# Moving two mask conversions and one GpSimd step within the tile loop of a fused two-layer graph attention kernel

## The chip, the core and the metric

The kernel runs on one core of a Trainium2 chip. The metric is the device time in microseconds (us) of one execution. The kernel before takes 1496.66 us (median of 3 runs, 1495.69 to 1496.94).

Engine names follow the profile: PE is TensorE's matmul stream (PEld its weight loads), DVE is VectorE, ACT is ScalarE, POOL is GpSimd, SP is SyncE, which here only issues DMAs.

## The reference

Two graph attention layers over N = 6144 nodes with 128 features, each followed by a residual and a layer norm. `adj` is a 6144 x 6144 int32 matrix (144 MB), read once.

```python
# layer 0: scores from x, the adjacency as a mask, softmax, mix the rows of `input`
anchor_adj = jnp.einsum('md,de,ne->mn', x, weight, input)
scores = jnp.where(adj > 0, anchor_adj, NEG_PAD)
atten = jax.nn.softmax(scores / 0.07, axis=1)
x = _layernorm(x + atten @ input)
# layer 1: scores s1[i] + s2[j], same adjacency
Wh = x @ W
e = jax.nn.leaky_relu((Wh @ a1)[:, None] + (Wh @ a2)[None, :], negative_slope=0.2)
att = jax.nn.softmax(jnp.where(adj > 0, e, NEG_INF), axis=1)
x = _layernorm(x + jax.nn.elu(att @ Wh))
```

## The kernel before

Every engine has its own instruction stream, written out in program order and held together by semaphores: a `wait_ge` stops that engine's whole stream until the count is there.

Layer 0 is the first stage (about 1011 us of the 1495). It goes over 48 tiles of 128 rows. A tile has 12 chunks of 512 columns. The program is a loop of steps: step t of all engines holds 12 chunk slots c = 0 to 11, and in slot c:

- PE turns (transposes, L551) chunk c - 3 of tile t - 1 (for c below 3: chunk c + 9 of tile t - 2; three chunks of a tile go through a DMA transpose instead, so slots 3 to 5 turn nothing). Then it makes the scores of chunk c of tile t (three matmuls, L562 to L564), and then multiplies an older turned chunk with the values (L527 and L529, "attend").
- ACT copies the turned chunk out of PSUM as the fp16 high part `pT_hi` (L705), and takes the exponential of a chunk of tile t - 1 (L716).
- DVE does, in this order within a slot: for odd c, the masked sum and running maximum of two chunks of scores (L856, "pair" k = c // 2); the low part `pT_lo` of the turned chunk (L865); at some slots a mask conversion `make_mask` (L829); `xT_low` in slot 5; the small softmax and layer norm steps of tile t - 2 (L883 to L907); `x1_all` (L910) in slot 0; the row maximum and the exponent's bias (L915, L919) in slot 11.

The int32 adjacency of a tile comes in four quarters of 1536 columns. `make_mask(t, q)` converts quarter q of tile t to a bf16 mask `neg_mask` (0 or a huge negative number). It waits for the quarter's DMA (`adj_in`), for the pairs of tile t - 1 that still read the old mask (`masked`), and for POOL's packing of the old mask (`edges_set`). Quarters 0 and 1 of tile t + 1 are made in step t, in slots 6 and 8; quarters 2 and 3 of tile t in slots 0 and 2 of step t. `make_edges` on POOL (L394) packs a mask to bytes, and SP stores them in DRAM for layer 1.

POOL's order in step t (`tile_rstd`) is: edges of quarter 2, `score_cols` (L405 to L411), edges of quarter 3, `moved_low` (L417, 3.1 us), edges (t + 1, 0), edges (t + 1, 1), and then the reciprocal square root `rstd` (L435), which waits for the variance that DVE makes in slot 10 (`ve_set`). `x1_all` on DVE waits for it.

Two PSUM banks (NPT = 2) hold turned chunks. PE may turn the n-th chunk only when DVE has made `pT_lo` of the chunk n - 2 (`after(pe, pT_lo_set, n + 1 - NPT)`). So the turning in slot 1 waits for the `pT_lo` of slot 11 of the step before.

SP loads a quarter of `adj` for the next tile as soon as `mask_set` says that its buffer is read, and then waits for and stores the edges of the same quarter, in the order q = 0 to 3. Layer 1 (the second stage) uses none of the functions that the change touches, and begins when the first stage has ended.

Of the kernel before, what the change touches and what calls it, by code (L numbers as in the profile page):

```python
# [36 lines left out]
def build(nc, x, adj, inp, w0, w1, a1, a2, edge_rows, out):  # L37
    N, D = x.shape
    NB = N // P
# [15 lines left out]
    with ExitStack() as ctx:  # L55
# [88 lines left out]
        def pairs_of(q):  # L144
            return ((q + 1) * QC + 1) // 2
# [100 lines left out]
        def after(eng, s, count):  # L246

            if not isinstance(count, int) or count > 0:
                eng.wait_ge(s, count)

        def x_step(known):

            return 10 if known == 0 else 5
# [24 lines left out]
        def tiles(eng, body):  # L278

            for t in range(NB + 3):  # L280
                body(t, t % 2, t)

        def scores_of(known):
            return known is None or known < NB
# [7 lines left out]
        def ends_tile(known):  # L292
            return 2 <= known < NB + 2
# [79 lines left out]
        def _(pool):  # L373
# [16 lines left out]
            def make_edges(t, q):  # L390

                after(pool, edges_out[q], 16 * t)
                pool.wait_ge(mask_set, QUARTERS * t + q + 1)
                nc.gpsimd.tensor_scalar(edge_bytes[:, q, :], neg_mask[:, q, :], 1.0 / MASK_BIG, 1.0, ALU.mult,  # L394
                                        ALU.add).then_inc(edges_set, 1)
# [4 lines left out]
            def score_cols(j):  # L400
                pool.wait_ge(x1_set, j + 1)
                x1 = x1_all[:, j, :]
                pool.wait_ge(wa_copied, 1)
                after(pool, s_set, j)
                nc.gpsimd.tensor_tensor(s_prod[:], x1.rearrange("p (a d) -> p a d", a=1).to_broadcast([P, 2, P]), wa_rep[:],  # L405
                                        ALU.mult).then_inc(s_prod_set, 1)
                if j == 0:
                    nc.gpsimd.tensor_copy(x1_total[:], x1).then_inc(total_set, 1)
                else:
                    pool.wait_ge(total_set, j)  # L410
                    nc.gpsimd.tensor_tensor(x1_total[:], x1_total[:], x1, ALU.add).then_inc(total_set, 1)  # L411

            def moved_low(tile):
                pool.wait_ge(moved_hi_set, tile + 1)
                if tile >= 1:
                    pool.wait_ge(movedT_in[(tile - 1) % 2], movedT_loads(tile - 1))
                nc.gpsimd.tensor_tensor(moved_lo[:], rows[:, tile % 2 * N:tile % 2 * N + MOVED * CHUNK], moved_hi[:],  # L417
                                        ALU.subtract).then_inc(moved_lo_set, 1)

            def tile_rstd(t, par, known):  # L420
                ahead = t < NB - 1
                if t < NB:
                    make_edges(t, 2)
                if t >= 3:
                    score_cols(t - 3)
                if t < NB:
                    make_edges(t, 3)
                if 1 <= t <= NB:
                    moved_low(t - 1)
                if ahead:  # L430
                    make_edges(t + 1, 0)
                    make_edges(t + 1, 1)
                if ends_tile(known):
                    pool.wait_ge(ve_set, t - 1)
                    nc.gpsimd.tensor_tensor(small[:, 4:5], small[:, 3:4], consts[:, 0:1], ALU.pow).then_inc(rstd_set, 1)  # L435

            tiles(pool, tile_rstd)

            def low_part(g, n):
# [359 lines left out]
        def _(dve):  # L799
# [23 lines left out]
            def make_mask(t, q, known):  # L823

                dve.wait_ge(adj_in[q], 16 * (t + 1))

                after(dve, masked, PAIRS * (t - 1) + pairs_of(q) if known != 0 else 0)
                after(dve, edges_set, QUARTERS * (t - 1) + q + 1 if known != 0 else 0)
                nc.vector.tensor_scalar(neg_mask[:, q, :], adj_sb[:, q, :], 0.0, -MASK_BIG, ALU.is_le,  # L829
                                        ALU.mult).then_inc(mask_set, 1)  # L830
# [6 lines left out]
            def tile_steps(t, par, known):  # L837
                for c in range(C):
# [29 lines left out]
                    if known == 0:  # L868
                        if c in (2, 5, 8):
                            make_mask(0, c // QC + 1, 0)  # L870
                        elif c >= C - 2:
                            make_mask(1, c - (C - 2), None)
                    else:
                        if c in (0, 2) and scores_of(known):
                            make_mask(t, 2 + c // 2, known)
                        if c in (6, 8) and (known is None or known < NB - 1):
                            make_mask(t + 1, (c - 6) // 2, None)
                    if c == x_step(known) and (known is None or known < NB - 1):
                        xT_low(t + 1, 1 - par)
                    if ends_tile(known):  # L880
# [31 lines left out]
                    if c == C - 1 and scores_of(known):  # L912
# [7 lines left out]
                                                ALU.add).then_inc(bias_set, 1)  # L920

            tiles(dve, tile_steps)

            dve.wait_ge(s_set, NB)
# [136 lines left out]
```

## Time and profile before

| | |
|---|---|
| median of 3 runs | 1496.66 us (1495.69 to 1496.94) |
| the profiled execution | 1496.94 us, span of its instructions 1495.2 us |
| PE busy | 1441.6 us, 96% of the span |
| DVE busy | 1330.0 us, 89% |
| ACT busy | 1064.7 us, 71% |
| POOL busy | 981.3 us, 66% |
| mean granted TensorE clock | 0.989 |
| DMA | 278.81 MB, mean 186 GB/s |

"Busy" is the share of the span in which an engine has an instruction under way. Busy shares average over both stages. In a timeline a row's second number is the duration of one instruction; DVE's instructions overlap by some 0.1 us, so what an instruction costs a full engine is the distance from its start to the next one's. A bracket at a row's end gives idle time before it and what ended that; small waits have no bracket.

### The profile page before, as it was taken

To read this page: it belongs to the slowest core of one execution; us is meant where nothing else is said; L and a number is where in the kernel's file an instruction comes from. 1 tells how busy PE (TensorE), PEld (TensorE's weight loads), DVE (VectorE), ACT (ScalarE), POOL (GpSimd) and SP (SyncE) were. 2 spreads that over 40 slices of the span, in tenths; PEclk is the share of its full clock that TensorE was granted. 3 is DMA by queue.
4 is the path that set the end of the run, shared out by engine and by line. 5 is a ranking of instruction groups with operands and counts; after the bars stand their busy time and mean duration, and the time that the engine had idled before them with its cause. 6 is when DMAs were issued, how large, how long until landed. Compare 5 with 4: busy or idle time off the path is not lost.

```text
span 1495.2 us, 28253 instructions
## 1 busy us (share of the span) xinstructions
PE 1441.6 (96%) x9853; PEld 1031.1 (69%) x9853; DVE 1330.0 (89%) x2303; ACT 1064.7 (71%) x2327; POOL 981.3 (66%) x628
## 2 busy tenths in 40 slices
PE   6799999999999999999999999997999999999996
PEld 3477777777777777777777777774566666666664
DVE  6999999999999999999999999967779797979794
ACT  3488888888888888888888888877745454646463
POOL 6445555555555555555555555537999999999995
PEclk9899999999999999999999999998999999999998
DMA  7798888888989888889988888753324443434420
GB/s 232 239 254 243 231 254 247 247 229 253 258 237 240 252 243 249 238 241 259 250 228 252 244 253 231 198 112 88 88 66 99 85 99 85 97 86 91 93 57 14
DMA packets 378749, 278.81 MB, mean 186 GB/s; under 512 B 307696, under 2 KB 354032, under 8 KB 378608
## 3 DMA queue, kind: packets, MB, share of 16 engines
q1 hardware_dynamic: 378608, 277.01, 68.9%
q8 instruction: 79, 1.29, 0.3%
q14 instruction: 62, 0.51, 0.1%
HBM read 160.56 MB, written 40.89 MB: 135 GB/s over the span
## 4 chain that ended last, share of the span: by engine, by line
PE 89%; DVE 4%; POOL 3%; issue 2%; ACT 1%; DMA 0%; SPq 0%; ACTq 0%; DVEq 0%; POOLq 0%
PE ps L527 16%; PE ps L551 13%; PE ps L611 11%; PE ps L604 10%; PE ps L529 8%; PE ps L564 8%; PE ps L563 8%; PE ps L562 8%; PE ps L588 5%; POOL p_lo L448 2%; DVE vals L815 1%; PE ps L622 1%; DVE neg_mask L829 1%; DVE rows L856 1%; ACT rows L716 0%
## 5 line engine op out<-in xcount | busy, mean ns | idle before, releaser
L394 POOL TENSOR_SCALAR edges<-neg_mask 128x1536 uint8<-128x1536 bf16 x192 | 283.9, 1479 | 334.3 <-DVE neg_mask L829 334.2
L716 ACT ACTIVATE rows<-rows,exp_bias 128x512 f32<-128x512 f32 x576 | 415.1, 721 | 42.5 <-DVE exp_bias L919 42.5
L448 POOL TENSOR_TENSOR p_lo<-p,p_hi 128x1024 fp32r<-128x1024 f32 x180 | 424.7, 2396 | 13.3 <-PE ps L588 7.7
L946 DVE SCALAR_TENSOR_TENSOR p<-ps,e_col,edgesT 128x1024 f32<-128x1024 f32 x288 | 349.0, 1277 | 62.1 <-PE ps L581 37.5
L856 DVE CUSTOM_DVE_ANT_0 rows<-ps,neg_mask 128x1024 f32<-128x1024 f32 x288 | 351.1, 1219 | 34.4 <-PE ps L564 27.6
L705 ACT CAST pT_hi<-ps 128x512 f16<-128x512 f32 x432 | 251.6, 582 | 133.1 <-PE ps L551 124.8
L527 PE MATMUL ps<-vals,pT_hi 128*128 128x256 f16 x1728 | 332.0, 273 | 1.2 <-ACT att L698 0.8
L745 ACT CAST p_hi<-p 128x1024 fp32r<-128x1024 f32 x180 | 185.1, 1047 | 176.6 <-DVE p L946 174.4
L529 PE MATMUL ps<-vals,pT_lo 128*128 128x128 f16 x1728 | 308.9, 219 | 0.0
L865 DVE TENSOR_TENSOR pT_lo<-ps,pT_hi 128x512 f16<-128x512 f32 x432 | 287.8, 684 | 17.7 <-ACT pT_hi L705 17.7
L551 PE MATMUL ps<-ident,rows 128*128 128x128 f32 x1728 | 263.5, 275 | 5.1 <-DVE pT_lo L865 4.1
L562 PE MATMUL ps<-zT,xT_hi 128*128 128x512 f16 x576 | 219.6, 381 | 5.9 <-DVE vals L815 4.2
L829 DVE TENSOR_SCALAR neg_mask<-adj_sb 128x1536 bf16<-128x1536 int32 x192 | 219.7, 1144 | 0.1
L563 PE MATMUL ps<-zT,xT_hi 128*128 128x512 f16 x576 | 219.5, 381 | 0.0
L564 PE MATMUL ps<-zT,xT_lo 128*128 128x512 f16 x576 | 219.3, 381 | 0.0
L527 PEld LDWEIGHTS ps<-vals,pT_hi 128*128 128x128 f16 x1728 | 169.3, 98 | 66.2 <-DVE pT_lo L865 1.9
L611 PE MATMUL ps<-p,vals 128*128 128x512 f32 x432 | 204.5, 596 | 0.0
L529 PEld LDWEIGHTS ps<-vals,pT_lo 128*128 128x128 f16 x1728 | 169.3, 98 | 49.6 <-issue 0.3
L551 PEld LDWEIGHTS ps<-ident,rows 128*128 128x128 f32 x1728 | 184.7, 142 | 16.6 <-issue 3.8
L604 PE MATMUL ps<-p_hi,vals_hi 128*128 128x512 f32 x360 | 157.8, 519 | 6.7 <-POOL vals_lo L444 4.1
L417 POOL TENSOR_TENSOR moved_lo<-rows,moved_hi 128x1536 f16<-128x1536 f32 x48 | 149.4, 3113 | 6.5 <-ACT moved_hi L710 2.7
L611 PEld LDWEIGHTS ps<-p,vals 128*128 128x128 f32 x432 | 81.5, 190 | 60.7 <-issue 52.4
(108 smaller groups left out, 1730.7 us busy)
## 6 DMA issues: line engine op xcount, KB each, us to landing
adj_sb<-adj SPq DMA_DIRECT2D x192, 768.0 KB, 5.3
edge_rows<-edges SPq DMA_DIRECT2D x192, 192.0 KB, 4.8
rows<-inp SPq DMA_DIRECT2D x4, 768.0 KB, 9.4
xq<-x SPq DMA_DIRECT2D x48, 64.0 KB, 2.6
xr<-x SPq DMA_DIRECT2D x48, 64.0 KB, 1.9
out<-y_w SPq DMA_DIRECT2D x5, 512.0 KB, 3.6
movedT<-moved_hi SPq DMA_TRANSPOSE x48, 5.4
movedT<-moved_lo SPq DMA_TRANSPOSE x48, 4.1
```

Of the source, the lines that this page charges most:

```text
L448: nc.gpsimd.tensor_tensor(p1_lo[:, m % LO_SLOTS, :], p1[:, (NB * g + n) % P_SLOTS, :], p1_hi[:, m % HI_SLOTS, :].bitcast(F32), ALU.subtrac ...
L527: nc.tensor.matmul(acc, p_hi, vals[:, jb, :], start=(bc == MOVED and b == 0), stop=False, skip_group_check=True)
L529: mm = nc.tensor.matmul(acc[:, P:2 * P], p_lo, vals[:, jb, 0:P], start=False, stop=(bc == MOVED - 1 and b == BPC - 1), skip_group_check=True)
L551: mm = nc.tensor.transpose(ps[:, PT0 + n % NPT, b * P:(b + 1) * P], rows[:, pb * N + bc * CHUNK + b * P:pb * N + bc * CHUNK + (b + 1) * P] ...
L562: nc.tensor.matmul(scores_bank(c), xT_hi[:, par, :], zT[:, 0, cols], start=True, stop=False)
L563: nc.tensor.matmul(scores_bank(c), xT_hi[:, par, :], zT[:, 1, cols], start=False, stop=False)
L564: nc.tensor.matmul(scores_bank(c), xT_lo[:, par, :], zT[:, 0, cols], start=False, stop=True).then_inc(scored, 1)
L604: mm = nc.tensor.matmul(acc_half(g % 2, i), v[:, k, :], p1_hi[:, m % HI_SLOTS, i * CHUNK:(i + 1) * CHUNK], start=(n == 0 and v is vals1_hi ...
L611: mm = nc.tensor.matmul(acc_half(g % 2, i), vals1[:, n, :], p1[:, (NB * g + n) % P_SLOTS, i * CHUNK:(i + 1) * CHUNK], start=(n == 0), stop ...
L716: nc.scalar.activation(row_chunk(1 - par, c), row_chunk(1 - par, c), ACT.Exp, bias=exp_bias[:, 1 - par:2 - par], scale=EXP_SCALE, accum_ou ...
L856: nc.vector.tensor_tensor_reduce(row_pair(par, k), scores_pair(k), neg_mask_row[:, 2 * k * CHUNK:2 * (k + 1) * CHUNK], 1.0, -3.0e38, ALU.a ...
L946: nc.vector.scalar_tensor_tensor(out=p1[:, (NB * g + n) % P_SLOTS, :], in0=ps[:, R_ROW:R_ROW + 2, :].rearrange("p b w -> p (b w)"), scalar ...
```

## The change

In `tile_steps` on DVE, for every step but the first, `make_mask(t + 1, 0)` goes from slot 6 to slot 4, and `make_mask(t + 1, 1)` from slot 8 to slot 10. In `tile_rstd` on POOL, `rstd` now stands between the edges of quarters 0 and 1 of tile t + 1. No instruction is added or removed, and SP's, PE's and ACT's streams are as before.

```diff
@@ tile_rstd, GpSimd @@
                 if ahead:
                     make_edges(t + 1, 0)
-                    make_edges(t + 1, 1)
                 if ends_tile(known):
                     pool.wait_ge(ve_set, t - 1)
                     nc.gpsimd.tensor_tensor(small[:, 4:5], small[:, 3:4], consts[:, 0:1], ALU.pow).then_inc(rstd_set, 1)
+                if ahead:
+                    make_edges(t + 1, 1)
@@ tile_steps, VectorE @@
                         if c in (0, 2) and scores_of(known):
                             make_mask(t, 2 + c // 2, known)
-                        if c in (6, 8) and (known is None or known < NB - 1):
-                            make_mask(t + 1, (c - 6) // 2, None)
+                        if c in (4, 10) and (known is None or known < NB - 1):
+                            make_mask(t + 1, c // 10, None)
```

The change adds a line, so lines from L434 on count one higher in the kernel after.

Place 1: DVE's stream from slot 9 to slot 11 of a step in mid-loop (`xr` is the residual row block, `small` holds per-row scalars, L856 is the pair, L865 `pT_lo`). Before:

```order
L898 SCALAR_TENSOR_TENSOR xr<-att,small,xr 128x128 [waits u1_set]
L865 TENSOR_TENSOR pT_lo<-ps,pT_hi 128x512 [waits pT_hi_set]
L902 BN_STATS stats<-xr 128x6 [waits u_set]
L904 BN_AGGR moments<-stats 128x2 [waits stats_set]
L907 TENSOR_SCALAR small<-moments 128x1 [waits moments_set]
L856 ISA rows,part_max<-ps,neg_mask 128x1024 [waits scored,turned,mask_set]
L856 ISA part_max 128x1
L865 TENSOR_TENSOR pT_lo<-ps,pT_hi 128x512 [waits pT_hi_set]
```

The same place of the kernel after, on DVE:

```order
L899 SCALAR_TENSOR_TENSOR xr<-att,small,xr 128x128 [waits u1_set]
L866 TENSOR_TENSOR pT_lo<-ps,pT_hi 128x512 [waits pT_hi_set]
L830 TENSOR_SCALAR neg_mask<-adj_sb 128x1536 [waits edges_set,masked,adj_in1]
L903 BN_STATS stats<-xr 128x6 [waits u_set]
L905 BN_AGGR moments<-stats 128x2 [waits stats_set]
L908 TENSOR_SCALAR small<-moments 128x1 [waits moments_set]
L857 ISA rows,part_max<-ps,neg_mask 128x1024 [waits scored,turned,mask_set]
L857 ISA part_max 128x1
L866 TENSOR_TENSOR pT_lo<-ps,pT_hi 128x512 [waits pT_hi_set]
```

The mask of quarter 1 now stands between the `pT_lo` of slot 10 and the variance, ahead of the last pair and of the `pT_lo` of slot 11.

Place 2: DVE's stream from slot 3 to slot 5 (L883 and L885 are the softmax sum and its reciprocal). Before:

```order
L856 ISA rows,part_max<-ps,neg_mask 128x1024 [waits turned,scored,moved_lo_set,mask_set]
L856 ISA part_max 128x1
L883 TENSOR_REDUCE small<-part_sum 128x1
L885 RECIPROCAL small<-small 128x1 [waits sum_set]
L856 ISA rows,part_max<-ps,neg_mask 128x1024 [waits scored,turned,mask_set]
L856 ISA part_max 128x1
L820 SCALAR_TENSOR_TENSOR xT_lo<-ps,xT_hi 128x128 [waits xT_hi_set]
```

And after:

```order
L857 ISA rows,part_max<-ps,neg_mask 128x1024 [waits turned,scored,moved_lo_set,mask_set]
L857 ISA part_max 128x1
L884 TENSOR_REDUCE small<-part_sum 128x1
L886 RECIPROCAL small<-small 128x1 [waits sum_set]
L830 TENSOR_SCALAR neg_mask<-adj_sb 128x1536 [waits edges_set,masked,adj_in0]
L857 ISA rows,part_max<-ps,neg_mask 128x1024 [waits scored,turned,mask_set]
L857 ISA part_max 128x1
```

The mask of quarter 0 now stands ahead of the pair of slot 5 instead of the pair of slot 7.

Place 3: POOL's stream over one step (L417 is `moved_low`). Before:

```order
L394 TENSOR_SCALAR edges<-neg_mask 128x1536 [waits mask_set,edges_out3]
L417 TENSOR_TENSOR moved_lo<-rows,moved_hi 128x1536 [waits movedT_in1,moved_hi_set]
L394 TENSOR_SCALAR edges<-neg_mask 128x1536 [waits mask_set,edges_out0]
L394 TENSOR_SCALAR edges<-neg_mask 128x1536 [waits mask_set,edges_out1]
L435 TENSOR_TENSOR small<-small,consts 128x1 [waits ve_set]
L394 TENSOR_SCALAR edges<-neg_mask 128x1536 [waits mask_set,edges_out2]
```

And after:

```order
L394 TENSOR_SCALAR edges<-neg_mask 128x1536 [waits mask_set,edges_out3]
L417 TENSOR_TENSOR moved_lo<-rows,moved_hi 128x1536 [waits movedT_in1,moved_hi_set]
L394 TENSOR_SCALAR edges<-neg_mask 128x1536 [waits mask_set,edges_out0]
L434 TENSOR_TENSOR small<-small,consts 128x1 [waits ve_set]
L394 TENSOR_SCALAR edges<-neg_mask 128x1536 [waits mask_set,edges_out1]
L394 TENSOR_SCALAR edges<-neg_mask 128x1536 [waits mask_set,edges_out2]
```

The edges of quarter 1 now come behind `rstd`.

## Rows read from the trace of the kernel before

**Rows 1.** Busy us of PE, PEld, DVE, ACT, POOL in a stretch; granted clock, DMA share, GB/s
```profile
597.27:617.17 19.90, 19.90 (x171) 14.89 (x170) 18.93 (x38) 16.39 (x41) 10.70 (x9) 1.00 0.84 241
...
997.00:1011.00 14.00, 11.08 (x121) 9.89 (x120) 8.20 (x22) 8.14 (x23) 1.70 (x3) 1.00 1.09 206
```

**Rows 2.** Waits of PE from 80 to 960 us: who waited for whom, total us, times, longest
```profile
PE ps L551 <- DVE pT_lo L865: 0.3, 1, 0.3
```

**Rows 3.** Timeline of PE: start us, us, line, operation, count
```profile
91.24 0.63 PE L551 MATMUL ps<-ident,rows 128*128 128x128 f32 x4
...
603.22 0.38 PE L564 MATMUL ps<-zT,xT_lo 128*128 128x512 f16 x1
...
605.85 0.61 PE L551 MATMUL ps<-ident,rows 128*128 128x128 f32 x4
...
607.60 0.61 PE L551 MATMUL ps<-ident,rows 128*128 128x128 f32 x4
...
609.45 0.63 PE L551 MATMUL ps<-ident,rows 128*128 128x128 f32 x4
...
967.71 0.63 PE L551 MATMUL ps<-ident,rows 128*128 128x128 f32 x4
```

**Rows 4.** Timeline of DVE, slot 8 of a step to slot 0 of the next
```profile
602.70 0.95 DVE L829 TENSOR_SCALAR neg_mask<-adj_sb 128x1536 bf16<-128x1536 int32 x1
603.78 1.23 DVE L856 CUSTOM_DVE_ANT_0 rows<-ps,neg_mask 128x1024 f32<-128x1024 f32 x1
...
606.18 0.68 DVE L865 TENSOR_TENSOR pT_lo<-ps,pT_hi 128x512 f16<-128x512 f32 x1
606.78 0.28 DVE L902 BATCH_NORM_STATS2 stats<-xr 128x6 f32<-128x128 f32 x1
...
608.61 0.69 DVE L865 TENSOR_TENSOR pT_lo<-ps,pT_hi 128x512 f16<-128x512 f32 x1
...
610.07 0.95 DVE L829 TENSOR_SCALAR neg_mask<-adj_sb 128x1536 bf16<-128x1536 int32 x1
610.93 0.34 DVE L910 TENSOR_SCALAR x_all<-xr,moments,small 128x128 f32<-128x128 f32 x1
```

**Rows 5.** Timelines of PE and DVE, one step in which DVE was late
```profile
408.21 0.61 PE L551 MATMUL ps<-ident,rows 128*128 128x128 f32 x4
...
408.42 1.23 DVE L856 CUSTOM_DVE_ANT_0 rows<-ps,neg_mask 128x1024 f32<-128x1024 f32 x1 [0.34 <-issue]
...
410.40 0.63 PE L551 MATMUL ps<-ident,rows 128*128 128x128 f32 x4 [0.28 <-DVE pT_lo L865]
```

**Rows 6.** Timeline of DVE, slots 3 to 5
```profile
615.94 0.17 DVE L885 RECIPROCAL small<-small 128x1 f32<-128x1 f32 x1
616.57 1.23 DVE L856 CUSTOM_DVE_ANT_0 rows<-ps,neg_mask 128x1024 f32<-128x1024 f32 x1 [0.46 <-PE ps L564]
```

**Rows 7.** Timeline of POOL around it, and its rstd step of slot 10
```profile
607.55 0.55 POOL L435 TENSOR_TENSOR small<-small,consts 128x1 f32<-128x1 f32 x1 [2.28 <-DVE small L907]
...
614.85 1.47 POOL L394 TENSOR_SCALAR edges<-neg_mask 128x1536 uint8<-128x1536 bf16 x1 [0.98 <-DVE neg_mask L829]
616.40 3.11 POOL L417 TENSOR_TENSOR moved_lo<-rows,moved_hi 128x1536 f16<-128x1536 f32 x1
```

**Rows 8.** Timelines of POOL and DVE early in the kernel
```profile
22.36 4.51 POOL L386 TENSOR_SCALAR vals<-rows 128x1536 f16<-128x1536 f32 x1 [0.42 <-DMA rows<-inp]
...
26.58 1.11 DVE L829 TENSOR_SCALAR neg_mask<-adj_sb 128x1536 bf16<-128x1536 int32 x1
...
26.96 2.06 POOL L394 TENSOR_SCALAR edges<-neg_mask 128x1536 uint8<-128x1536 bf16 x1
...
58.14 2.63 DVE L829 TENSOR_SCALAR neg_mask<-adj_sb 128x1536 bf16<-128x1536 int32 x1
```

**Rows 9.** Timeline of PE after that last mask
```profile
62.67 0.76 PE L551 MATMUL ps<-ident,rows 128*128 128x128 f32 x4 [2.37 <-DVE pT_lo L865]
```

**Rows 10.** DMA issues of the page: KB each, median us to landing
```profile
adj_sb<-adj SPq DMA_DIRECT2D x192, 768.0 KB, 5.3
```

## The prediction

> **What bounds the kernel now.** I read the busy time of single stretches first, because the page's shares average over two stages. One tile period of the first stage lasts 19.90 us, and in it PE is busy 19.90 of 19.90 us at granted clock 1.00, DVE 18.93, ACT 16.39, POOL 10.70 [rows 1]. PE sets the time of the stage, and DVE has less than 1 us per tile in hand. Freeing DVE, POOL or a DMA therefore gives next to nothing; the question is only whether the moved work makes PE wait.
>
> The table of waits is read next, and it misleads: from 80 to 960 us it gives PE one wait for `pT_lo`, of 0.3 us [rows 2]. The start times tell more. The turnings (L551) of slots 11 and 0 start at 605.85 and 607.60, one slot of 1.75 us apart; that of slot 1 starts at 609.45, after 1.85 us, and takes 0.63 where the others take 0.61 [rows 3]. About 0.1 us is missing, too small for a bracket. By the code that turning waits for the `pT_lo` of slot 11. DVE has it done at 608.61 + 0.69 = 609.30 [rows 4], 0.15 ahead of PE's start. So DVE is already the one that comes last at this place, once in each step from 91.24 to 967.71 [rows 3], which is (967.71 - 91.24) / 19.90 = 44 periods, 45 places.
>
> One step shows what DVE's lateness costs there. DVE's pair of slot 11 stood 0.34 us for "issue"; PE's turning of slot 1 came 410.40 - 408.21 = 2.19 us after that of slot 0 instead of 1.85, so all of the 0.34 us reached PE [rows 5].
>
> **The change, part by part.** No instruction is added or removed. Four things move.
>
> (a) Quarter 1's mask goes from slot 8 to slot 10, behind the `pT_lo` at 606.18 and ahead of the variance at 606.78 [rows 4]. What decides is the run of DVE work from the pair of slot 9 (603.78) to the `pT_lo` of slot 11 (609.30). It holds no bracket of idle time. Can the run start earlier, now that the mask ahead of it is gone? The mask ends at 602.70 + 0.95 = 603.65, and the pair starts 0.13 later, where DVE's next instruction otherwise starts 0.09 before the end of a mask (610.93 against 610.07 + 0.95) [rows 4]. So the pair waits for its scores, whose last matmul starts at 603.22 and takes 0.38 [rows 3]. It could gain at most 603.78 - 603.60 = 0.18; I take nothing. The inserted mask costs a full engine 610.93 - 610.07 = 0.86 us, with POOL idle, as it is in slot 10: POOL waits 2.28 us there for the variance [rows 4, 7]. Hence `pT_lo` of slot 11 is done 0.86 us later, and PE, which waits for it now, waits 0.86 longer. The bounds are 0.86 - 0.18 = 0.68 and the mask's whole 0.95. Behind PE's stall every engine stands to the others as before, so nothing gives it back.
>
> Which steps: the mask in slot 10 of steps 2 to 46 hits slot 1 of steps 3 to 47, the 45 places counted above. In step 1 there is no variance yet. 45 x 0.86 = 38.7 us (30.6 to 42.8).
>
> (b) Quarter 0's mask goes from slot 6 to slot 4, behind the reciprocal, which starts at 615.94 and ends at 616.11 [rows 6]. POOL packs quarter 3 until 614.85 + 1.47 = 616.32 and starts `moved_low` at 616.40 [rows 7]. Early in the kernel the trace shows such a meeting: a mask starts at 26.58 while POOL works until 22.36 + 4.51 = 26.87, and ends at 27.69, 0.82 after POOL; POOL's next instruction, begun at 26.96, takes 2.06 instead of 1.47 [rows 7, 8]. So a mask stands still until POOL's instruction is done, and then POOL's next one stands. Here the mask would end at 616.32 + 0.82 = 617.14, the pair of slot 5 start at 617.05 instead of 616.57, and `moved_low` end some 0.7 late. The 0.48 us is covered: slots 6 and 7 lose a mask of at least 0.86, and PE's next need of DVE, the `pT_lo` of slot 6, is two slots (3.5 us) off. `moved_low` only feeds transposes used in the next step. I take 0; without that cover it would be 0.48 x 45 = 22 us.
>
> The Trainium skill's page "SBUF — State Buffer", section "Who interferes with whom", says that a VectorE operation in a two-port mode and a GpSimd operation exclude each other for a whole instruction, whoever issues first. By that rule the mask waits 0.2 us for the packing, as the sum above has it. The 26.58 row agrees [rows 8].
>
> (c) In step 1 PE waited 2.37 us for `pT_lo`, behind a mask of slot 6 that took 2.63 us beside `moved_low` [rows 8, 9]. Moved to slot 4 it meets the shorter packing instead. The gain lies between 0 and 2.37; I take the middle, 1.2 us.
>
> (d) On POOL `rstd` now comes ahead of the packing of quarter 1. POOL's stream blocks at that wait until the variance, now 0.86 late, then takes 0.55 for it [rows 7] and 1.47 for the packing. That ends near 607.55 + 0.86 + 0.55 + 0.1 + 1.47 = 610.53, before DVE's mask of slot 0 (610.07 + 0.86 = 610.93) and long before `x1_all` needs anything. Behind POOL's wait only the packing is queued, and behind that SP's store, the `xr` load and quarter 2's load. That load goes out when the mask of slot 0 is done, as now. Quarter 1's own load goes out some 4 us later than now; it lands in 5.3 us (median) [rows 10] and is used a tile later. Cost 0; if a load did come late, its delay would show in full on DVE, but there are 10 us of cover.
>
> Sum: 38.7 - 1.2 = +37.5 us on the profiled execution's 1496.94 us, 1534.4. That execution stands 0.3 above the median of the runs, so I forecast 1534.2. The case's own bounds are 30.6 - 2.4 = 28.2 and 42.8: 1525 to 1539.
>
> **The rivals.** First, `moved_low` wins the meeting of (b) in every tile. For it: it is next in POOL's stream and DVE has not begun. Against: at 26.96 the waiting mask came first. The mask would then last until 616.40 + 3.11 + 0.82 = 620.33. The only row for such a length is that of step 1, where 2.63 us of mask made 2.37 us of wait for PE; with some 2.4 us per tile, 45 x 2.4 = 108 on top: about 1642.
>
> Second, no change: DVE's 19.90 - 18.93 = 0.97 us of idle time per tile takes in the 0.86. For it: busy shares read that way, and the total work is the same. Against: 0.46 of it lies ahead of the pair of slot 5 [rows 6], and the run that PE waits for holds none. Time 1496.7.
>
> Third, faster: the mask leaves slot 8, the run of slots 9 to 11 starts earlier than the 0.86 that is put into it, and PE's wait of 0.1 us per tile goes, with the wait of step 1: 45 x 0.1 + 2.4 = 6.9, 1489.8. It decides from the point at which the pair of slot 9 can start before 602.92; its last matmul starts only at 603.22 [rows 3], so this needs my reading of the order of the waits to be wrong.
>
> A lower clock through PE's new gaps is no case of its own: from 997 to 1011 us PE is busy 11.08 of 14.00 us at granted clock 1.00 [rows 1], a larger idle share than 0.95 in 20.8.
>
> **Chances.** Forecast 84 in 100, first rival 6, no change 6, faster 4. A measurement of this kernel can tell 0.2%, 3 us, from no change. So faster 0.04, same 0.06, slower 0.90. The range is the forecast's own bounds, 1525 and 1539, with 1 us below and 3 us above for what one measurement can be off: 1524 to 1542. It leaves out the rivals, 16 in 100.
>
> **What would show it.** In the profile after, the tile period is 20.76 us instead of 19.90, with PE busy about 19.9 of it. PE's waits list L552 (turning) for `pT_lo` some 45 times with 0.8 to 0.95 us each, at slot 1. The masks in slot 4 take about 1.04 us, those in slot 10 about 0.95; none takes over 3. ACT's wait for the exponent's bias grows by 0.86 us per tile. The second stage keeps its length. The forecast is wrong if the turning of slot 1 still follows that of slot 0 by 1.85 us, or if PE waits in another slot: slot 8 would speak for the first rival.

## The result, and the profile after

| | before | after |
|---|---|---|
| median | 1496.8 us (4 runs, 1495.69 to 1497.08) | 1532.63 us (4 runs, 1532.19 to 1532.89) |
| ratio to before | | 1.0241, 95% interval 1.0223 to 1.0259 |
| profiled execution, span | 1496.94, 1495.2 us | 1532.11, 1530.3 us |
| PE busy | 1441.6 us, 96% | 1442.6 us, 94% |
| DVE busy | 1330.0 us, 89% | 1308.3 us, 85% |
| POOL busy | 981.3 us, 66% | 1009.0 us, 66% |

The change costs 35.8 us; the forecast was 37.5. DVE has less busy time than before and the kernel is slower. The work is the same, though: a mask that stands still behind a POOL instruction counts as busy. The sum of all mask durations falls from 219.6 to 201.3 us, which is 18.3 of DVE's 21.7 us, since the mask of slot 6 stood beside `moved_low` before. In the same way `moved_low`, which now stands behind the mask of slot 4, adds up to 176.4 us instead of 149.4, which is 27.0 of POOL's 27.7 us. Timeline of DVE in slot 6, before; `moved_low` runs until 616.40 + 3.11 = 619.51 there [rows 7]:

```profile
618.87 1.46 DVE L829 TENSOR_SCALAR neg_mask<-adj_sb 128x1536 bf16<-128x1536 int32 x1
```

Two tile periods of the kernel after, as the stretches of [rows 1] (busy us of PE, PEld, DVE, ACT, POOL, then granted clock, DMA share, GB/s):

```profile
628.95:649.72 20.77, 19.98 (x169) 14.89 (x170) 18.48 (x38) 16.39 (x40) 11.29 (x9) 1.00 0.86 237
649.72:670.49 20.77, 19.98 (x169) 14.89 (x170) 18.47 (x38) 16.39 (x40) 11.28 (x9) 1.00 0.90 235
```

The period is 20.77 us where it was 19.90, PE's busy time in it is the same, and the clock is full. PE's waits from 80 to 980 us (who waited for whom, total us, times, longest), which answer to [rows 2]:

```profile
PE ps L552 <- DVE pT_lo L866: 34.6, 43, 1.1
```

The wait that was too small for the table now fills it. The timeline of PE shows its place, against [rows 3]: the turnings of slots 11, 0 and 1.

```profile
645.26 0.61 PE L552 MATMUL ps<-ident,rows 128*128 128x128 f32 x4
647.01 0.61 PE L552 MATMUL ps<-ident,rows 128*128 128x128 f32 x4
649.72 0.63 PE L552 MATMUL ps<-ident,rows 128*128 128x128 f32 x4 [0.79 <-DVE pT_lo L866]
```

Slot 1 follows slot 0 by 2.71 us instead of 1.85, 0.86 more. The timeline of DVE on the same stretch, against [rows 4]:

```profile
643.19 1.22 DVE L857 CUSTOM_DVE_ANT_0 rows<-ps,neg_mask 128x1024 f32<-128x1024 f32 x1 [1.07 <-PE ps L565]
...
645.59 0.68 DVE L866 TENSOR_TENSOR pT_lo<-ps,pT_hi 128x512 f16<-128x512 f32 x1
646.19 0.95 DVE L830 TENSOR_SCALAR neg_mask<-adj_sb 128x1536 bf16<-128x1536 int32 x1
647.05 0.28 DVE L903 BATCH_NORM_STATS2 stats<-xr 128x6 f32<-128x128 f32 x1
...
648.89 0.69 DVE L866 TENSOR_TENSOR pT_lo<-ps,pT_hi 128x512 f16<-128x512 f32 x1
...
650.34 0.95 DVE L830 TENSOR_SCALAR neg_mask<-adj_sb 128x1536 bf16<-128x1536 int32 x1
```

DVE stands idle for 1.07 us ahead of the pair of slot 9, waiting for PE's scores, and is then 0.86 us late at the end of the run. That pair starts 645.26 - 643.19 = 2.07 us before PE's turning of slot 11, as it did before (605.85 - 603.78 [rows 3, 4]), so the run did not start earlier. The idle time that the old mask of slot 8 used lies ahead of the run; the mask was moved from there into the run, where there is none. DVE ends `pT_lo` at 649.58, and PE starts 0.14 us later; before it was 0.15.

How the mask of slot 4 meets POOL (timelines of DVE and POOL, against [rows 6, 7]):

```profile
655.12 1.47 POOL L394 TENSOR_SCALAR edges<-neg_mask 128x1536 uint8<-128x1536 bf16 x1 [0.98 <-DVE neg_mask L830]
...
656.32 1.08 DVE L830 TENSOR_SCALAR neg_mask<-adj_sb 128x1536 bf16<-128x1536 int32 x1
656.67 3.70 POOL L417 TENSOR_TENSOR moved_lo<-rows,moved_hi 128x1536 f16<-128x1536 f32 x1
657.33 1.21 DVE L857 CUSTOM_DVE_ANT_0 rows<-ps,neg_mask 128x1024 f32<-128x1024 f32 x1
```

The packing ends at 656.59, the mask 0.81 later at 657.40, and `moved_low`, begun at 656.67, takes 3.70 us instead of 3.11. The waiting mask comes first, and POOL's next instruction stands behind it. This is in line with the exclusion in the Trainium skill's page "SBUF — State Buffer", "Who interferes with whom".

**Where the 35.1 us between the two profiled spans lie.** The first and the last wait at slot 1, at 91.24 and 967.71 before [rows 3], are after (timeline of PE):

```profile
88.54 0.63 PE L552 MATMUL ps<-ident,rows 128*128 128x128 f32 x4 [0.80 <-DVE pT_lo L866]
...
1002.84 0.63 PE L552 MATMUL ps<-ident,rows 128*128 128x128 f32 x4 [0.80 <-DVE pT_lo L866]
```

The 44 periods between them take 914.30 instead of 876.47 us, 37.8 more or 0.86 each, and the first wait has 0.86 of its own. Against that stand 2.92 us that step 1 gained and 0.65 us by which the first turning came earlier (both measured on the turnings below). The change does nothing before that turning, and in the profiles of all kernels here, whatever their change, it starts between 54.66 and 56.03. From the last wait to the end it is 527.46 us, before 527.49. Sum: 37.83 + 0.86 - 2.92 - 0.65 - 0.03 = 35.1.

The first turnings of the kernel, which are those of step 1, before:

```profile
55.31 0.60 PE L551 MATMUL ps<-ident,rows 128*128 128x128 f32 x4
...
63.22 0.63 PE L562 MATMUL ps<-zT,xT_hi 128*128 128x512 f16 x1
...
65.78 0.93 PE L551 MATMUL ps<-ident,rows 128*128 128x128 f32 x4
...
69.61 0.61 PE L551 MATMUL ps<-ident,rows 128*128 128x128 f32 x4
```

and after:

```profile
54.66 0.60 PE L552 MATMUL ps<-ident,rows 128*128 128x128 f32 x4
...
59.01 0.63 PE L552 MATMUL ps<-ident,rows 128*128 128x128 f32 x4 [1.43 <-DVE pT_lo L866]
60.79 0.61 PE L552 MATMUL ps<-ident,rows 128*128 128x128 f32 x4
...
66.04 0.61 PE L552 MATMUL ps<-ident,rows 128*128 128x128 f32 x4
```

The first and the last row of each are the same two turnings, 14.30 us apart before and 11.38 after. Before, PE lost time not only at the turning with the bracket of [rows 9]: the next one comes 65.78 - 62.67 = 3.11 us later, the one behind it another 2.07, and neither has a bracket. After, the distances behind the one wait are 1.75 to 1.78 us.

What happened there before is in the durations: the score matmul at 63.22 took 0.63 us where such a matmul takes 0.38 [rows 3], and the turning at 65.78 took 0.93 instead of 0.61. The stretch from 63.50 to 66.00, in the form of [rows 1], gives the granted clock:

```profile
63.50:66.00 2.50, 2.50 (x13) 1.55 (x12) 1.63 (x2) 1.26 (x3) 1.47 (x1) 0.50 1.13 178
```

PE had been idle for the 2.37 us up to 62.67, with the clock still granted in full, and then worked at granted clock 0.50, the lower of the two levels (1.2 instead of 2.4 GHz), from some 0.4 us after it began again until about 66.4. In the kernel after, where PE's wait is 1.43 us, the granted clock is 1.00 all the way from 57.5 to 69 us. So of the 2.92 us some 1.2 lie ahead of the turning at 62.67, in a shorter wait, and 1.7 behind it, in the clock.

### The profile page after: what moved, and what is told of

The parts are those of the page before. It is cut to its first block, busy times and chain, and to the rows that moved or that the text cites. A ratio compares the mean times of both kernels' runs of the same rounds, so it can differ in the third digit from the quotient of the medians.

```text
span 1530.3 us, 28253 instructions
## 1 busy us (share of the span) xinstructions
PE 1442.6 (94%) x9853; PEld 1030.4 (67%) x9853; DVE 1308.3 (85%) x2303; ACT 1065.1 (70%) x2327; POOL 1009.0 (66%) x628
## 4 chain that ended last, share of the span: by engine, by line
PE 70%; DVE 16%; issue 6%; POOL 3%; ACT 1%; DVEq 0%; ACTq 0%; POOLq 0%
PE ps L612 11%; PE ps L528 11%; PE ps L605 10%; PE ps L552 9%; PE ps L565 6%; PE ps L564 6%; PE ps L563 6%; DVE pT_lo L866 6%; PE ps L530 5%; PE ps L589 5%; DVE rows L857 4%; DVE neg_mask L830 3%; POOL p_lo L449 2%; DVE xr L895 1%; PE ps L623 1%
## 5 line engine op out<-in xcount | busy, mean ns | idle before, releaser
L717 ACT ACTIVATE rows<-rows,exp_bias 128x512 f32<-128x512 f32 x576 | 415.2, 721 | 81.5 <-DVE exp_bias L920 81.5
L947 DVE SCALAR_TENSOR_TENSOR p<-ps,e_col,edgesT 128x1024 f32<-128x1024 f32 x288 | 349.0, 1276 | 62.2 <-PE ps L582 37.5
L434 POOL TENSOR_TENSOR small<-small,consts 128x1 f32<-128x1 f32 x48 | 26.6, 555 | 320.4 <-DVE small L908 320.4
L830 DVE TENSOR_SCALAR neg_mask<-adj_sb 128x1536 bf16<-128x1536 int32 x192 | 201.3, 1048 | 0.5 <-POOL edges L394 0.3
L417 POOL TENSOR_TENSOR moved_lo<-rows,moved_hi 128x1536 f16<-128x1536 f32 x48 | 176.4, 3675 | 6.5 <-ACT moved_hi L711 2.7
```

The costliest lines, as they stand in the source:

```text
L717: nc.scalar.activation(row_chunk(1 - par, c), row_chunk(1 - par, c), ACT.Exp, bias=exp_bias[:, 1 - par:2 - par], scale=EXP_SCALE, accum_ou ...
L947: nc.vector.scalar_tensor_tensor(out=p1[:, (NB * g + n) % P_SLOTS, :], in0=ps[:, R_ROW:R_ROW + 2, :].rearrange("p b w -> p (b w)"), scalar ...
```

## The experiments

My theory, the "run theory" of the expectations: DVE work costs time only where it stands between an event that PE gives DVE and an event that PE waits for, with no idle time of DVE in between. Here that is the run from the pair of slot 9 to `pT_lo` of slot 11, and there every inserted us costs a us. Rivals: the mask of quarter 0 carries a part; POOL's block at `rstd` does; DVE is so full that any late mask costs its time. Where an expectation speaks of the "lock", it means that a mask and a GpSimd instruction stand still for each other as at 26.58 [rows 8]. All kernels are the kernel before with the lines shown; only these three things are varied:

```diff
-                        if c in (6, 8) and (known is None or known < NB - 1):
-                            make_mask(t + 1, (c - 6) // 2, None)
+                        if c in (A, B) and (known is None or known < NB - 1):
+                            make_mask(t + 1, c // B, None)
```

A is the slot of quarter 0's mask, B that of quarter 1. "POOL new" is the change in `tile_rstd`, "POOL old" leaves it out. "Variance in slot 11" is

```diff
-                        if c == ATT_STEP + 2:
+                        if c == ATT_STEP + 3:
```

at both places where it stands (the batch norm statistics and `ve_set`), which puts these 0.68 us of DVE work behind the `pT_lo` of slot 11. In the table "slot 1 after slot 0" is the distance of the two turnings in mid-stage.

| kernel | A, B | POOL | variance | median us | ratio to before (95%) | slot 1 after slot 0 |
|---|---|---|---|---|---|---|
| m4_8 | 4, 8 | old | 10 | 1494.31 | 0.9987 (0.9978 to 0.9996) | 1.84 |
| pool_only | 6, 8 | new | 10 | 1496.5 | 0.9998 (0.9989 to 1.0007) | 1.84 |
| m4_8_var11 | 4, 8 | old | 11 | 1489.97 | 0.9954 (0.9942 to 0.9967) | 1.75 |
| m4_10_var11 | 4, 10 | new | 11 | 1562.91 | 1.0441 (1.0427 to 1.0456) | 2.02 |
| m4_10_var11_oldpool | 4, 10 | old | 11 | 1505.24 | 1.0068 (1.0049 to 1.0086) | 2.02 |
| m4_9 | 4, 9 | new | 10 | 1532.81 | 1.0242 (1.0226 to 1.0257) | 2.44 |
| m4_11 | 4, 11 | new | 10 | 1542.45 | 1.0306 (1.0291 to 1.0321) | 1.84 |
| m5_8 | 5, 8 | old | 10 | 1536.63 | 1.0267 (1.0252 to 1.0283) | 1.84 |
| m4_10_oldpool | 4, 10 | old | 10 | 1532.27 | 1.0242 (1.0225 to 1.0259) | 2.72 |
| m6_10 | 6, 10 | new | 10 | 1535.25 | 1.0260 (1.0245 to 1.0275) | 2.71 |

### Which of the three moves costs

m4_8, quarter 0's mask alone:

> The kernel before with quarter 0's mask moved from slot 6 to slot 4, quarter 1's left in slot 8, POOL as before. Run theory (only DVE work put between the pair of slot 9 and pT_lo of slot 11 costs, one for one): the tile period stays 19.90 us, PE's turning of slot 1 follows that of slot 0 by 1.85 us; step 1 alone gains some 2.9 us, so 1496.8 - 2.9 = 1493.9. Rival, the mask of quarter 0 costs a part of the 0.86 us per tile (it meets the packing and delays the pair of slot 5 by 0.48 us): period up to 20.38, up to 1515.

pool_only:

> Masks as before, only POOL's order changed: rstd ahead of the packing of quarter 1. Run theory: 1496.8 us, period 19.90, since the packing ends near 609.8 on the old time line and the mask of slot 0 starts at 610.07. Rival, the block of POOL at rstd is what delays DVE and PE: a good part of the 35.8 us shows here, 1510 to 1532.

m6_10, quarter 1's mask with POOL's new order:

> Only quarter 1's mask moved (slot 8 to 10), quarter 0's left in slot 6, POOL's new order. Run theory: the whole cost is here, 45 x 0.86 = 38.7 on 1496.8, 1535.5 us, without the gain of step 1. Rival, the mask of slot 4 carries part of the cost: clearly below 1532.

m4_10_oldpool, both masks without POOL's new order:

> The changed kernel's masks (slots 4 and 10) with POOL's old order. Run theory: POOL's order is of no effect here, 1532.6 us, period 20.77. The packing then comes right behind the mask of slot 10, ends near 608.9 on the old time line, and rstd follows. Rival, the two parts of the change belong together (rstd late behind the packing delays x1 and with it slot 0): above 1535.

The first is 2 us faster than before (2.9 expected), with 11.38 us in step 1 again where it was 14.30, so the gain of step 1 is the mask's own and no chance of one execution. The second changes nothing. The third costs 39 us by itself, the fourth the same 36 as the whole change. So all of the cost is quarter 1's mask, the small gain quarter 0's, and POOL's order has no effect with the variance in slot 10. The first two rivals fall; the third, that any late mask costs its time, is taken up with the variance in slot 11 below. PE's waits from 80 to 980 us in m4_10_oldpool:

```profile
PE ps L551 <- DVE pT_lo L865: 34.7, 43, 1.1
```

and in m6_10:

```profile
PE ps L552 <- DVE pT_lo L866: 34.6, 43, 1.1
```

### Is it the run, and to which instruction does it reach

m4_9, the mask one slot earlier, still inside:

> The changed kernel with quarter 1's mask in slot 9 instead of 10, still inside the run from the pair of slot 9 to pT_lo of slot 11. Run theory: as the changed kernel, period 20.77, 1532.6 us. Rival, the cost lies at the variance behind the mask (the small chain of slot 10 and rstd), and a mask ahead of it in slot 9 costs less: between 1497 and 1532.

This kernel is as slow as with the mask in slot 10, and the rival falls. The wait is only split over two turnings (timeline of PE, slots 11, 0 and 1):

```profile
604.92 0.61 PE L552 MATMUL ps<-ident,rows 128*128 128x128 f32 x4
606.94 0.63 PE L552 MATMUL ps<-ident,rows 128*128 128x128 f32 x4
609.38 0.63 PE L552 MATMUL ps<-ident,rows 128*128 128x128 f32 x4 [0.50 <-DVE pT_lo L866]
```

Slot 0 comes 2.02 and slot 1 another 2.44 us later: 0.27 + 0.69 = 0.96 over two slots of 1.75, against 0.96 in one place in the changed kernel. The mask in slot 9 also delays `pT_lo` of slot 10, for which the turning of slot 0 waits.

m4_8_var11, the same run made shorter:

> As m4_8, and the variance (three small DVE instructions, 0.68 us) goes from slot 10 to slot 11, behind pT_lo of slot 11. Run theory: PE's wait of 0.09 us per tile goes, the turning of slot 1 follows that of slot 0 by 1.75 us, period 19.81, 1493.9 - 45 x 0.09 = 1489.8 us, faster than both kernels. Rival, that 0.1 us belongs to something else (ACT or a restart of PE): period stays 19.90, 1493.9.

The kernel takes 1489.97 us, against 1489.8 expected. The turnings of slots 0, 1 and 2 are now evenly spaced (timeline of PE):

```profile
601.99 0.61 PE L551 MATMUL ps<-ident,rows 128*128 128x128 f32 x4
603.74 0.61 PE L551 MATMUL ps<-ident,rows 128*128 128x128 f32 x4
605.49 0.61 PE L551 MATMUL ps<-ident,rows 128*128 128x128 f32 x4
```

The period is 19.80 us. So the 0.1 us per tile in the kernel before was a wait for DVE, though the table of waits had it not; and this kernel is 0.46% faster than before.

### Taking 0.68 us out of the run of the changed kernel

> The changed kernel with the variance moved from slot 10 to slot 11, out of the run that gained the mask. Run theory: the run grows by 0.86 - 0.68 = 0.18 us instead of 0.86, period 20.08, 1532.6 - 45 x 0.68 = 1502.0 us. Rival, a mask in slot 10 costs its time wherever its neighbours stand, since DVE is full: 1532.6.

The kernel takes 1562.91 us, more than any other here: the expectation missed by 61 us, although slot 1 does follow slot 0 by the expected 2.02 us. The timelines of DVE, POOL and PE show why:

```profile
667.97 0.55 POOL L434 TENSOR_TENSOR small<-small,consts 128x1 f32<-128x1 f32 x1 [7.89 <-DVE small L908]
668.61 1.47 POOL L394 TENSOR_SCALAR edges<-neg_mask 128x1536 uint8<-128x1536 bf16 x1
...
668.65 2.24 DVE L830 TENSOR_SCALAR neg_mask<-adj_sb 128x1536 bf16<-128x1536 int32 x1
...
672.94 0.28 PE L528 MATMUL ps<-vals,pT_hi 128*128 128x256 f16 x1 [1.18 <-DVE pT_lo L866]
```

With the variance later, `rstd` is later, and with POOL's new order the packing behind it runs beside DVE's mask of slot 0. The mask then lasts until the packing's end at 670.08 and 0.81 more. DVE is late in slot 0, and PE waits in attend of slot 3, a place that none of my sums had: its turning of slot 6 follows that of slot 2 by 7.14 us instead of 5.79, and 45 x 1.35 = 61 us. The packing was what I had counted as free in part (d) of the prediction: in the changed kernel it ends at 648.47 + 1.47 = 649.94, 0.4 us ahead of the mask at 650.34 (timeline of POOL, after):

```profile
648.47 1.47 POOL L394 TENSOR_SCALAR edges<-neg_mask 128x1536 uint8<-128x1536 bf16 x1
```

The packing's record starts only 0.04 us before the mask's. That it goes first by so little isn't what decides the cost, as the first such step of m4_10_var11 shows (timelines of POOL and DVE):

```profile
90.05 3.85 POOL L394 TENSOR_SCALAR edges<-neg_mask 128x1536 uint8<-128x1536 bf16 x2
90.07 0.95 DVE L830 TENSOR_SCALAR neg_mask<-adj_sb 128x1536 bf16<-128x1536 int32 x1
90.94 1.49 DVE L911 TENSOR_SCALAR x_all<-xr,moments,small 128x128 f32<-128x128 f32 x1
```

There the mask went first and took its 0.95 us, but `x_all` behind it took 1.49 instead of 0.34, and PE's turning of slot 6 still came 97.63 - 90.62 = 7.01 us after that of slot 2. So what cost in this step was that the packing ran at all while DVE went through the mask and `x_all` of slot 0. The test is the same kernel with POOL's old order:

> As m4_10_var11 (masks in slots 4 and 10, variance in slot 11), but with POOL's old order: the packing of quarter 1 ahead of rstd. In m4_10_var11 the packing began at 668.61, 0.04 us before DVE's mask of slot 0 at 668.65, which then took 2.24 us instead of 0.95. Lock theory: with the old order the packing follows the mask of slot 10 at once and is done before slot 0, the mask of slot 0 takes 0.95 again, period 20.08, about 1502 us. Rival, the late variance itself costs (x1 waits for rstd): stays near 1563.

The kernel takes 1505.24 us, 58 us less by POOL's order alone. The mask of slot 0 is short again, and POOL packs ahead of `rstd` (timelines of POOL and DVE):

```profile
610.43 1.47 POOL L394 TENSOR_SCALAR edges<-neg_mask 128x1536 uint8<-128x1536 bf16 x1 [5.60 <-DVE neg_mask L829]
612.71 0.55 POOL L435 TENSOR_TENSOR small<-small,consts 128x1 f32<-128x1 f32 x1 [0.80 <-DVE small L907]
...
613.39 0.95 DVE L829 TENSOR_SCALAR neg_mask<-adj_sb 128x1536 bf16<-128x1536 int32 x1
```

Slot 1 follows slot 0 by 2.02 us: 1.75 + 0.09 + 0.86 - 0.68 = 2.02, as the run theory has it. The 3 us above the expectation are the turnings of slots 2 and 6, 5.86 us apart instead of 5.79. PE loses these 0.07 us at attend of slot 3, the place where it waited in m4_10_var11; what makes them was not tested. Against m4_8_var11, which differs only in the slot of quarter 1's mask, the period is 20.15 instead of 19.80 us: the mask in slot 10 costs 0.35 us per tile here and not its 0.86, so the third rival falls too. And the order on POOL, of no effect in the change as made, is worth 58 us when the variance stands one slot later.

### Meetings of a mask with POOL

m4_11, the mask outside the run but the packing then beside the next mask:

> The changed kernel with quarter 1's mask in slot 11, behind pT_lo of slot 11 and so outside the run. Run theory alone: slot 1's turning comes 1.85 us after slot 0's again, about 1494 us. With the lock: the packing of quarter 1 begins near 610.3 on the old time line and ends near 611.8, the mask of slot 0 (ready at 610.93) takes some 1.7 us more, pT_lo of slot 1 is done near 614.6 and PE wants it near 613.6 for attend in slot 3: a wait of about 1.1 us there, period 21.0, about 1544 us.

The kernel takes 1542.45 us, against 1544 expected. Slot 1 is back at 1.84 us, so the run's cost is gone; in its place stands a wait in attend. Timelines of POOL, DVE and PE:

```profile
635.78 1.47 POOL L394 TENSOR_SCALAR edges<-neg_mask 128x1536 uint8<-128x1536 bf16 x1 [2.22 <-DVE neg_mask L830]
...
636.39 1.68 DVE L830 TENSOR_SCALAR neg_mask<-adj_sb 128x1536 bf16<-128x1536 int32 x1
...
640.12 0.28 PE L528 MATMUL ps<-vals,pT_hi 128*128 128x256 f16 x1 [0.89 <-DVE pT_lo L866]
```

The packing ends at 637.25 and the mask at 638.07, again 0.82 later. PE's wait adds up to 38.1 us in 43 places, and its turning of slot 6 follows that of slot 2 by 6.85 us instead of 5.79, 1.06 more per tile. So a mask in slot 11 costs nothing through the run, but its packing costs through the meeting. A mask there without such a meeting was not run.

m5_8, quarter 0's mask under `moved_low`:

> The kernel before with quarter 0's mask in slot 5 (behind the pair) instead of 6. There it starts at 617.7 on the old time line, while moved_low holds POOL from 616.4 to 619.5. Lock theory: the mask takes 2.6 us in every tile, pT_lo of slot 6 is done at 621.3 instead of 618.9, PE wants it at 620.5 for the turning of slot 8: a wait of 0.93 us, period 20.83, about 1539 us. Rival, the mask and moved_low share the memory ports and both go a little slower: mask near 1.5 us, no wait, 1496.

Timelines of POOL, DVE and PE:

```profile
620.76 3.11 POOL L417 TENSOR_TENSOR moved_lo<-rows,moved_hi 128x1536 f16<-128x1536 f32 x1
...
622.07 2.61 DVE L829 TENSOR_SCALAR neg_mask<-adj_sb 128x1536 bf16<-128x1536 int32 x1
...
623.10 0.61 PE L551 MATMUL ps<-ident,rows 128*128 128x128 f32 x4
...
625.69 0.63 PE L551 MATMUL ps<-ident,rows 128*128 128x128 f32 x4 [0.67 <-DVE pT_lo L865]
```

The kernel takes 1536.63 us, against 1539 expected. The mask takes 2.61 us in nearly every tile, as expected, `moved_low` keeps its 3.11, and the turning of slot 8 comes 2.59 us after that of slot 7, 0.84 more than 1.75 (expected 0.93). The rival, that both share and slow a little, falls.

## Why the prediction was right, and where it was off

- **The bound.** PE sets the period, and the wait below the table's threshold is DVE's: shown by m4_8_var11, where it goes and the period falls to 19.80.
- **(a) The mask in the run, 45 x 0.86.** The period grew by 0.86, and m6_10 shows that this move alone does it. That PE passes on DVE's delay one for one, read from a single late step [rows 5], held in mid-stage throughout. The choice to take nothing for an earlier start of the run held too; the pair of slot 9 does wait for PE's scores (bracket of 1.07 us) and stands to PE as before (2.07 us).
- **The wait of ACT** for the exponent's bias went from 42.5 to 81.5 us in all, 0.87 per tile over 45, as said.
- **(b) The mask beside the packing, 0.** Held: 1.08 us instead of the 1.04 worked out, the mask before `moved_low`, and no wait of PE. m4_8 measures the move alone at no cost per tile.
- **(c) The gain of step 1.** This term missed, and with it its bounds: 1.2 us, 0 to 2.37, against 2.92 measured. I took the one bracket of [rows 9] for the whole loss. The step left out the clock: after that wait PE worked at granted clock 0.50, which has no bracket and shows only in the durations and distances, and about 1.7 of the 2.92 us are from there. The bracketed wait itself did not go; one of 1.43 us stayed. The prediction looked at the clock for PE's new gaps of 0.95 us, and rightly found no case there (granted clock 1.00 after), but not for the old gap of 2.37. The term's miss is 1.7 of the 2.4 us between the forecast difference and that of the profiled spans; the rest is the first turning, 0.65 us earlier.
- **(d) POOL's new order, 0.** Right for this kernel, as pool_only and m4_10_oldpool show. The margin, 0.4 us between the packing's end and the mask of slot 0, stood in the sum of (d), but I gave it no price. m4_10_var11, where the packing starts some 1.8 us later against that mask, shows a price of 58 us; what a smaller shift costs was not run.
- **The first rival's price.** It wasn't seen in slot 4, so its own case was not measured. But I priced it at 2.4 us per tile from step 1, where PE's clock fell behind the wait and 1.43 us of wait stayed when that mask was gone; the same length of mask in every tile of m5_8 (2.61 us) cost 0.84 us each. The price was probably too high, though a mask of over 4 us, as that rival had it, was not run.
- **The second rival,** that DVE's 0.97 us of idle time takes in the mask, fails: after, DVE has 2.3 us idle per tile (20.77 - 18.48), and PE waits all the same. The idle time stands ahead of the run.
- **The third,** that the run starts earlier by more than what is put in, fails with the same bracket.

## What to carry to other kernels

When one engine is at 100% of a stretch, list for each wait of that engine the run of work on the other engine that ends in it, back to the last idle time there; in this kernel, work moved into such a run cost its full time, and work taken out of it gave back what PE had waited, whatever the busy shares said. Moving work past the end of the run is not free by itself: in slot 11 the mask cost nothing through the run and 1.06 us per tile through its packing. Measure distances between the starts of like instructions: small waits that repeat have no bracket and show only there, and so does a lower clock behind a long wait. And where VectorE's conversions and GpSimd's instructions pass each other with less than half a microsecond between them, work out what a meeting would cost, for every VectorE instruction of that stretch and not only for the nearest.

## What the runs showed of the hardware

- A mask conversion (int32 to bf16, 128 x 1536, 0.95 us alone) and a GpSimd instruction don't overlap. Where the GpSimd instruction was first, the mask ends 0.80 to 0.83 us after it in all meetings of these kernels' traces: beside packings of 1.47 us (durations 1.08, 1.68 and 2.24), beside the last part of `score_cols` (1.16) and beside `moved_low` (1.46 and 2.61). `x_all`, a 128x128 f32 operation with scalars, stood still too in the one meeting that it had (1.49 us instead of 0.34).
- When GpSimd has its next instruction ready and a mask is waiting, the mask goes first, and GpSimd's record then contains the wait: `moved_low` reads 3.68 to 3.70 us instead of 3.11 in 45 of the 48 tiles after. In one more tile both records start at 365.54; the mask took 0.96 and `moved_low` 3.92. In the other two no mask was waiting.
- A record that contains such a wait counts as busy time. The same work read 21.7 us less on DVE and 27.7 us more on POOL after the change.
- After 2.37 us without work PE worked for some 3 us at granted clock 0.50 (before, from about 63.1 to 66.4 us); after 1.43 us without work in the same step it kept 1.00 (after), and so it did through the 0.8 us waits of every tile.
- One packing of 1.47 us that runs beside slot 0's mask or `x_all`, instead of ahead of them, was worth 58 us of the kernel, since it repeats in every tile.
